# A round opens with its product and two max streams ahead of TensorE's wait for the rows of maxima

## The chip, the cores and the metric

The kernel runs on one core of one Trainium2 chip. The metric is the device time of one execution in microseconds. The kernel before takes 975.52 us (median of three runs, 972.21 to 976.02).

## What is computed

A transformer layer over four batches of 512 tokens of 256 features, in float32. First an attention-free layer with a banded position bias (`xattn`) and its two-layer MLP, then, on the normalised result, two blocks of sixteen attention heads of sixteen features each, mixed by a softmax over their two routing scores, and at last a choice of two experts of eight per batch. The part that this case is about is the attention of the heads:

```python
q = einsum('btd,mdhk->mbhtk', n1, mha_wq) + mha_bq      # m = 2 blocks, h = 16 heads, k = 16 features
kk = einsum('btd,mdhk->mbhtk', n1, mha_wk) + mha_bk
v = einsum('btd,mdhk->mbhtk', n1, mha_wv) + mha_bv
scores = einsum('mbhtk,mbhsk->mbhts', q, kk) / sqrt(16)
attn = softmax(scores, axis=-1)
ctx = einsum('mbhts,mbhsk->mbthk', attn, v)
```

There are 32 heads per batch, each with a 512 x 512 matrix of scores. The softmax is computed with the true maximum of each row taken off ahead of the exponential.

## The kernel before

All four batches go through one program (`batch_row`): batch 0 written out, batches 1 and 2 in a loop, batch 3 written out. Each engine has its own function with its instructions in a fixed order; engines meet by semaphores only. The order of TensorE's work around the change is written out by hand in one loop, lines 1316 to 1365.

**Rounds and steps.** The 32 heads of a batch are taken in 8 rounds (`HT`) of 4 heads (`NJ`). A round has 8 steps (`PER_ROUND`), so a batch has 64 (`STEPS`). The loop variable `s` counts the steps of the scores. A head's scores are computed twice. Twelve steps ahead (`LEAD`, `m = s + 12`) `score_for_max` (L1265) streams the scores of 128 query rows against all keys into one of three banks of PSUM ("a max stream"), and VectorE reduces each to its row maxima (`maxima`, L965). In step `s` itself `score` (L1274) computes the transposed scores, keys on the partitions, into one of three other banks, and ScalarE takes the exponential (L716) into `PROB`. Every step has two halves and so two max streams and two scores, in the order max, score, max, score. Scores of step 0 to 63 exist, max streams for `m` of 0 to 63, so that the last twelve steps have no max stream.

**How the maximum gets into the scores.** The operands of both products are "stacks" in `QS` and `KS` (four slots, the fourth called `QS_lent` and `KS_lent`): parts of q and k, written by DMAs of SyncE (`stack_rounds`, L436), eight per round, for rounds 4 and later behind the last score that used the slot. Two more rows of `QS`, 96 and 97, hold the negated maxima. When the max streams of a round are done, VectorE splits them in two parts (L993, L994), TensorE transposes these (`turn_max`, L1297), VectorE copies them to `max_rows` (L979), and ScalarE issues a DMA of 16 KB that writes them into the stack (`stack_max`, L692), in step 6 of the round before the one that needs them. The scores of the round contract over 98 rows, the max streams over 96: only the scores need the rows of maxima.

**The wait.** At the first step of a round (`s % 8 == 0`, the "opening") TensorE waits for that DMA (L1338), 8 times a batch and 32 times in all. Behind the wait, in the same step, come the product with V of two steps (`value_product`, L1299: four matmuls of 17 columns of weights, 128 x 512 each, every second step from step 6 on, shown as x8 in the profile because each float32 matmul counts twice) and then the two halves. At a round's opening the product is the second half of its block of probabilities and brings no wait of its own. The first opening of a batch (round 0) has no product.

**Other work in the loop.** In step 6 of a round TensorE turns the finished output of the round before (four transposes of C, L1364, behind three waits), in step 4 it turns the maxima. In the last steps of a batch work for the next batch lies between (turns, projections).

Of the kernel before, what the change touches and what calls it, by code (L numbers as in the profile page):

```python
# [54 lines left out]
STEPS = HT * NJ * 2  # L55
PER_ROUND = NJ * 2
# [44 lines left out]
def build(nc, x, ctx_in, g_xattn, g_ffn, wq, bq, wk, bk, wv, bv, wo, bo, pos_bias, gamma, beta, w1, b1,  # L101
# [3 lines left out]
    with stack:  # L105
# [132 lines left out]
        def count(name, per):  # L238
            return Count(sem(name), per)
# [88 lines left out]
        max_stacked = [count(f"max_stacked{s}", 16 * len(range(s, HT, 2))) for s in range(2)]  # L328
# [750 lines left out]
        def _(pe):  # L1079
            def product(dst, lhs, rhs, n):  # L1080

                for k in range(n):
                    a = pe.matmul(dst, lhs(k), rhs(k), start=(k == 0), stop=(k == n - 1))  # L1083
                return a
# [49 lines left out]
            def turn(b, bank, src, made, done):  # L1134

                for h in range(2):
                    turn_half(b, bank, src, made, done, h)

            def project_k(b, i):
                if i == 0:  # L1140
                    pe.wait_ge(embT_made.sem, embT_made.at(b, 2))
                product(PS[:, i, :], lambda k: WK[:, k, i * P:(i + 1) * P], lambda k: embT[:, k, :], ND).then_inc(k_done.sem, 1)

            def project_q(b, i):
                product(PS[:, 2 + i, :], lambda k: WQ[:, k, i * P:(i + 1) * P], lambda k: embT[:, k, :], ND).then_inc(q_done.sem, 1)
# [18 lines left out]
            def batch_row(b, before, after):  # L1164
# [100 lines left out]
                def score_for_max(m, half):  # L1265

                    g, i = m // PER_ROUND, m % PER_ROUND
                    n, t, j, slot = 2 * m + half, 2 * (i % 2) + half, i // 2, g % RING
                    if n >= MAX_BANKS:
                        pe.wait_ge(max_red.sem, max_red.at(b, n - MAX_BANKS + 1))  # L1270
                    pe.matmul(PS[:, n % MAX_BANKS, :], QS[slot][0:ROW_MAX, j, t * P:(t + 1) * P], KS[slot][0:ROW_MAX, j, :],  # L1271
                              start=True, stop=True).then_inc(max_mm.sem, 1)

                def score(s, half):  # L1274

                    r, step, u = s // PER_ROUND, s % PER_ROUND, 2 * s + half
                    j, slot, st = step % NJ, r % RING, 2 * (step // NJ) + half
                    if u < SCORE_BANKS:
                        if SCORE_BANK + u == ROUTE_BANK:
                            pe.wait_ge(logits_made.sem, logits_made.at(b, 1))  # L1280
                        elif SCORE_BANK + u in VALUE_BANKS:
                            pe.wait_ge(mv_copied.sem, mv_copied.at(b, NT))
                        else:
                            pe.wait_ge(qk_lo.sem, qk_lo.at(b, 2 * NJ))
                    else:
                        pe.wait_ge(exped.sem, exped.at(b, u - SCORE_BANKS + 1))
                    pe.matmul(PS[:, SCORE_BANK + u % SCORE_BANKS, :], KS[slot][0:ROWS, j, st * P:(st + 1) * P],  # L1287
                              QS[slot][0:ROWS, j, :], start=True, stop=True).then_inc(scored.sem, 1)

                def turn_max(g):  # L1290

                    pe.wait_ge(max_split.sem, max_split.at(b, g))
                    if g == 1:
                        pe.wait_ge(mv_copied.sem, mv_copied.at(b, 2))
                    if g >= 4:
                        pe.wait_ge(cn_made.sem, cn_made.at(b, g - 3))
                    pe.transpose(PS[0:2 * NT * NJ, 7, 0:P], max_parts[:, (g - 1) % 2, :], ident[:, :]).then_inc(max_turned.sem, 1)  # L1297

                def value_product(blk, half):  # L1299

                    if not 0 <= blk < 2 * HT:
                        return
                    st = 2 * (blk % 2) + half
                    if half == 0:
                        pe.wait_ge(exped.sem, exped.at(b, 2 * NJ * (blk + 1)))
                        if blk == 0:
                            pe.wait_ge(v_ones.sem, v_ones.at(b, 1))
                        if blk % 2 == 0 and blk >= 2:
                            pe.wait_ge(c_copied.sem, c_copied.at(b, blk // 2))
                    for j in range(NJ):  # L1310
                        a = pe.matmul(PS[QUAD * j:QUAD * j + KD + 1, 6, :], V[:, st, HT * j + blk // 2, :],  # L1311
                                      PROB[:, blk % 2, j, half, :], start=(st == 0), stop=(st == NT - 1))
                    if half == 1:
                        a.then_inc(pv_done.sem, 1)

                for s in range(-LEAD, LAST_STEP):
                    m, r = s + LEAD, s // PER_ROUND
                    if after is not None:
                        if s == TURN_STEP:
                            pe.wait_ge(max_red.sem, max_red.at(b, 2 * STEPS))  # L1320
                            turn(after, 0, emb, (emb_made, 1), emb_turned)
                        if s in (PROJECT_STEP, PROJECT_STEP + 2):
                            project_k(after, (s - PROJECT_STEP) // 2)
                        if s in (QUERY_STEP, QUERY_STEP + 2):
                            if s > QUERY_STEP:
                                pe.wait_ge(exped.sem, exped.at(b, 2 * STEPS))
                            project_q(after, (s - QUERY_STEP) // 2)
                    g, i = m // PER_ROUND, m % PER_ROUND
                    if m == PER_ROUND:
                        turn_max(1)  # L1330
                    if m < STEPS and i % (2 if g < 2 else 4) == 0:
                        j = i // 2 if g < 2 else i // 2 + 1
                        pe.wait_ge(stacked[g % RING][j].sem, stacked[g % RING][j].at(b, 4 * 16 * len([r for r in range(g % RING, g + 1, RING) if r < 2 or j % 2])))
                    if m < STEPS and i == 0:
                        if g == LENT:
                            pe.wait_ge(lent_made.sem, lent_made.at(b, 3 * 16))
                    if 0 <= s < STEPS and s % PER_ROUND == 0:
                        pe.wait_ge(max_stacked[r % 2].sem, max_stacked[r % 2].at(b, 16 * (r // 2 + 1)))  # L1338
                    if s >= 2 and s % 2 == 0:
                        value_product((s - 2) // NJ - 1, (s - 2) % NJ // 2)  # L1340
                    for half in range(2):
                        if m < STEPS:
                            score_for_max(m, half)
                        if 0 <= s < STEPS:
                            score(s, half)
                    if 0 <= m < 2 * NJ - EARLY_QK:
                        project_qk(EARLY_QK + m)
                    if VALUE_STEP <= m < VALUE_STEP + ND * NT:
                        values((m - VALUE_STEP) // ND, (m - VALUE_STEP) % ND)
                    if m == ROUTE_STEP:  # L1350

                        pe.wait_ge(sum_wide_made.sem, sum_wide_made.at(b, 1))
                        product(PS[:, ROUTE_BANK, 0:M], lambda k: sum_wide[:, k, :], lambda k: RW[:, k, :], ND).then_inc(route_done.sem, 1)
                    if i == 0 and 2 <= g <= HT:
                        turn_max(g)
                    if s % PER_ROUND == PER_ROUND - 2 and r >= 1:

                        pe.wait_ge(c_copied.sem, c_copied.at(b, r))
                        if r + 1 <= HT:
                            pe.wait_ge(max_copied.sem, max_copied.at(b, min(r + 2, HT)))  # L1360
                        if r >= 2:
                            pe.wait_ge(cn_made.sem, cn_made.at(b, r - 1))
                        for t in range(NT):
                            a = pe.transpose(PS[:, 7, t * P:(t + 1) * P], C[:, (r - 1) % 2, t * P:(t + 1) * P], ident[:, :])  # L1364
                        a.then_inc(c_turned.sem, 1)
# [53 lines left out]
            project_v(0)  # L1419
            turn_ek(0)  # L1420
            batch_row(0, None, 1)
            with pe.Fori(1, B - 1) as b:
                batch_row(b, b - 1, b + 1)
            batch_row(B - 1, B - 2, None)
            spin(LAST_SPIN_BANK, SPINS["sums"])
            route_experts(B - 1)
# [31 lines left out]
```

## Time and profile before

| | |
|---|---|
| median of three runs | 975.52 us (972.21 to 976.02) |
| profiled execution | 974.23 us |
| its span | 972.5 us |
| TensorE busy | 917.9 us, 94% of the span |
| TensorE's weight loads | 541.3 us, 56% |
| VectorE busy | 631.6 us, 65% |
| ScalarE busy | 417.2 us, 43% |
| GpSimd busy | 107.1 us, 11% |
| mean granted TensorE clock | 0.993 |

The profile is that of one execution. Its own time is to be compared with its span, and both with the runs. Busy shares are means over stages with different limits. In the rows, PE is TensorE's matmuls, PEld its weight loads (they run beside the matmuls), DVE VectorE, ACT ScalarE, SPq and ACTq the DMA issues of SyncE and ScalarE. A row of the timeline is: start in us, length in us, engine, line, operation, tiles, count, and in brackets the idle time of the engine in front of it, with what ended it.

### The profile page before, as it was taken

What the parts mean: (1) busy time and instruction counts of PE and PEld (TensorE: products, weight loads), DVE (VectorE), ACT (ScalarE), POOL (GpSimd) and SP (SyncE); (2) the same over time, 40 slices, a digit from 0 to 9 for tenths busy, and PEclk for the clock granted to TensorE, in tenths of its full rate; (3) what the DMA queues carried; (4) which work ended last, traced back from release to release, by engine and by line L of the source; (5) the groups of instructions that cost most, each with busy time, mean ns of one, the idle gap of its engine ahead of it and who ended that gap; (6) DMA issues with size and microseconds to landing.
All of it is one profiled execution on the core that took longest, in us unless ns stands there. A gap on an engine that the chain in (4) does not pass through costs nothing.

```text
span 972.5 us, 12645 instructions
## 1 busy us (share of the span) xinstructions
PE 917.9 (94%) x4133; PEld 541.3 (56%) x4133; DVE 631.6 (65%) x1281; ACT 417.2 (43%) x789; POOL 107.1 (11%) x108
## 2 busy tenths in 40 slices
PE   7898899999999989999899999999999998999988
PEld 3746545445766545554775744544676754554545
DVE  4757788883744598883671678887383468887221
ACT  2110356674321347666212236667331135777420
POOL 6221000000421000000411100000032100000000
PEclk8999999999999999999999999999999999999999
DMA  8201488702200379721120068850220047870020
GB/s 277 59 1 22 75 108 106 108 3 87 87 0 1 78 102 121 86 55 54 37 87 1 25 104 110 105 96 3 87 87 0 1 90 101 117 89 1 2 87 22
DMA packets 43248, 65.21 MB, mean 67 GB/s; under 512 B 9734, under 2 KB 29100, under 8 KB 42924
## 3 DMA queue, kind: packets, MB, share of 16 engines
q1 hardware_dynamic: 41576, 63.81, 36.8%
q8 instruction: 36, 0.59, 0.3%
q10 hardware_dynamic: 1412, 0.53, 0.2%
q14 instruction: 32, 0.26, 0.1%
q0 software_dynamic: 192, 0.01, 0.0%
HBM read 25.99 MB, written 2.10 MB: 29 GB/s over the span
## 4 chain that ended last, share of the span: by engine, by line
PE 70%; DVE 11%; DMA 6%; issue 5%; ACT 4%; SPq 3%; DVEq 0%; POOL 0%; ACTq 0%
PE PS L1083 32%; PE PS L1311 11%; PE PS L1271 10%; PE PS L1287 9%; DVE neg_max L965 4%; DMA QS<-max_rows 3%; PE PS L1383 3%; SPq L436 2%; ACT PROB L716 1%; DMA WO<-in_L_xattn_wo 1%; PE PS L1364 1%; DMA KS<-k_parts 1%; PE PS L1131 1%; PE PS L1372 1%; DVE y_den L886 1%
## 5 line engine op out<-in xcount | busy, mean ns | idle before, releaser
L965 DVE TENSOR_REDUCE neg_max<-PS 128x1 f32<-128x512 f32 x512 | 321.2, 680 | 48.8 <-PE PS L1271 46.4
L716 ACT ACTIVATE PROB<-PS 128x512 f32<-128x512 f32 x512 | 272.1, 600 | 111.7 <-PE PS L1287 110.7
L1271 PE MATMUL PS<-KS,QS 96*128 96x512 f32 x384 | 175.4, 472 | 7.6 <-DMA KS<-k_parts 3.9
L1287 PE MATMUL PS<-QS,KS 98*128 98x512 f32 x384 | 151.8, 402 | 0.8 <-ACT PROB L716 0.8
L1311 PE MATMUL PS<-PROB,V 128*17 128x512 f32 x1024 | 133.8, 598 | 5.7 <-DMA QS<-max_rows 5.0
L1271 PEld LDWEIGHTS PS<-KS,QS 96*128 96x128 f32 x384 | 71.8, 188 | 104.7 <-DVE neg_max L965 79.8
L521 POOL TENSOR_TENSOR rstd<-var_eps,minus_half 128x2 f32<-128x2 f32 (+1 forms) x40 | 32.2, 804 | 670.7 <-DVE var_eps L796 670.7
L1287 PEld LDWEIGHTS PS<-QS,KS 98*128 98x128 f32 x384 | 72.2, 190 | 18.1 <-ACT PROB L716 8.9
L611 ACT ACTIVATE geluT<-PS 128x512 f32<-128x512 f32 x32 | 19.1, 597 | 107.2 <-PE PS L1083 107.2
L1083 PE MATMUL PS<-actT,W 128*128 128x512 f32 x128 | 57.7, 610 | 1.1 <-ACT actT L648 1.1
L1083 PE MATMUL PS<-W,hT 128*128 128x256 f32 x256 | 56.0, 379 | 0.9 <-DVE hT L908 0.9
L1271 PE MATMUL PS<-KS_lent,QS_lent 96*128 96x512 f32 x128 | 55.2, 431 | 0.0
L1083 PEld LDWEIGHTS PS<-W,hT 128*128 128x128 f32 x256 | 48.6, 190 | 9.6 <-issue 3.2
L1287 PE MATMUL PS<-QS_lent,KS_lent 98*128 98x512 f32 x128 | 50.5, 435 | 2.4 <-ACT PROB L716 2.4
L648 ACT ACTIVATE actT<-PS,COLS 128x256 f32<-128x256 f32 x32 | 16.7, 562 | 76.1 <-PE PS L1131 76.1
L1311 PEld LDWEIGHTS PS<-PROB,V 128*17 128x17 f32 x1024 | 17.7, 95 | 54.4 <-issue 31.0
L870 DVE SCALAR_TENSOR_TENSOR X<-PS,out_w,X 128x512 f32<-128x512 f32 x16 | 12.0, 749 | 50.7 <-PE PS L1083 50.7
L1083 PEld LDWEIGHTS PS<-actT,W 128*128 128x128 f32 x128 | 24.6, 194 | 32.1 <-issue 30.5
L1271 PEld LDWEIGHTS PS<-KS_lent,QS_lent 96*128 96x128 f32 x128 | 24.2, 189 | 31.8 <-DVE neg_max L965 27.2
L908 DVE TENSOR_SCALAR hT<-PS,COLS 128x512 f32<-128x512 f32 x16 | 12.0, 750 | 39.5 <-PE PS L1083 39.5
L1287 PEld LDWEIGHTS PS<-QS_lent,KS_lent 98*128 98x128 f32 x128 | 22.7, 189 | 23.5 <-ACT PROB L716 19.3
L1260 PE MATMUL PS<-MWV,actT 128*128 128x512 f32 x64 | 32.7, 591 | 0.0
(166 smaller groups left out, 1204.9 us busy)
## 6 DMA issues: line engine op xcount, KB each, us to landing
W<-in_L_xattn_w SPq DMA_DIRECT2D x8, 1024.0 KB, 7.6
QS<-q_parts SPq DMA_DIRECT2D x64, 128.0 KB, 4.6
KS<-k_parts SPq DMA_DIRECT2D x64, 128.0 KB, 4.9
QS<-q_parts SPq DMA_DIRECT2D x64, 64.0 KB, 2.3
KS<-k_parts SPq DMA_DIRECT2D x64, 64.0 KB, 2.3
QS_lent<-q_parts SPq DMA_DIRECT2D x32, 128.0 KB, 4.8
KS_lent<-k_parts SPq DMA_DIRECT2D x32, 128.0 KB, 4.9
x_in<-in_x SPq DMA_DIRECT2D x4, 512.0 KB, 3.5
```

Source lines behind the costliest of these rows:

```text
L436: sp.dma_start(dst.bitcast(F32), src.bitcast(F32)).then_inc(stacked[r % RING][tiles.stop - 1].sem, 16)
L521: nc.gpsimd.tensor_tensor(rstd[:, h, 0:w], var_eps[:, h, 0:w], minus_half[:, 0:w], ALU.pow).then_inc(done.sem, 1)
L611: act.activation(geluT[:, i, :], PS[:, 6 + i % 2, :], ACT.Gelu).then_inc(gelu_made.sem, 1)
L648: a = act.activation(dst[:, i, h * HW:(h + 1) * HW], PS[:, bank + h, i * HW:(i + 1) * HW], ACT.Identity, scale=col(scale, i), bias=col(bia ...
L716: act.activation(PROB[:, blk % 2, s % NJ, half, :], PS[:, SCORE_BANK + u % SCORE_BANKS, :], ACT.Exp, scale=KD ** -0.5).then_inc(exped.sem, 1)
L965: nc.vector.tensor_reduce(neg_max[:, g % 2, c:c + 1], PS[:, n % MAX_BANKS, :], AX.X, ALU.max, negate=True).then_inc(max_red.sem, 1)
L1083: a = pe.matmul(dst, lhs(k), rhs(k), start=(k == 0), stop=(k == n - 1))
L1260: a = pe.matmul(PS[:, VALUE_BANKS[t], :], actT[:, k, t * P:(t + 1) * P], MWV[:, k, :, :].rearrange("p m d -> p (m d)"), start=(k == 0), st ...
L1271: pe.matmul(PS[:, n % MAX_BANKS, :], QS[slot][0:ROW_MAX, j, t * P:(t + 1) * P], KS[slot][0:ROW_MAX, j, :], start=True, stop=True).then_inc ...
L1287: pe.matmul(PS[:, SCORE_BANK + u % SCORE_BANKS, :], KS[slot][0:ROWS, j, st * P:(st + 1) * P], QS[slot][0:ROWS, j, :], start=True, stop=Tru ...
L1311: a = pe.matmul(PS[QUAD * j:QUAD * j + KD + 1, 6, :], V[:, st, HT * j + blk // 2, :], PROB[:, blk % 2, j, half, :], start=(st == 0), stop= ...
L1383: a = pe.matmul(PS[:, t, 0:D], ctxT[:, j, t * P:(t + 1) * P], MWO[:, j, :], start=(j == 0), stop=(j == NJ - 1))
```

## The change

At an opening the product with V is issued first, then the two max streams of the step (where there are any), then the wait for the rows of maxima, and then the two scores. In all other steps the order stays: product, max, score, max, score. No instruction is added or dropped.

```diff
--- before.py
+++ after.py
@@ -1334,12 +1334,16 @@
                     if m < STEPS and i == 0:
                         if g == LENT:
                             pe.wait_ge(lent_made.sem, lent_made.at(b, 3 * 16))
-                    if 0 <= s < STEPS and s % PER_ROUND == 0:
-                        pe.wait_ge(max_stacked[r % 2].sem, max_stacked[r % 2].at(b, 16 * (r // 2 + 1)))
                     if s >= 2 and s % 2 == 0:
                         value_product((s - 2) // NJ - 1, (s - 2) % NJ // 2)
+                    opens = 0 <= s < STEPS and s % PER_ROUND == 0
+                    if opens:
+                        for half in range(2):
+                            if m < STEPS:
+                                score_for_max(m, half)
+                        pe.wait_ge(max_stacked[r % 2].sem, max_stacked[r % 2].at(b, 16 * (r // 2 + 1)))
                     for half in range(2):
-                        if m < STEPS:
+                        if m < STEPS and not opens:
                             score_for_max(m, half)
                         if 0 <= s < STEPS:
                             score(s, half)
```

## Rows read from the trace of the kernel before

**Rows 1.** The page: the chain that ended last, share of the span by line.

```profile
PE PS L1083 32%; PE PS L1311 11%; PE PS L1271 10%; PE PS L1287 9%; DVE neg_max L965 4%; DMA QS<-max_rows 3%; PE PS L1383 3%; SPq L436 2%; ACT PROB L716 1%; DMA WO<-in_L_xattn_wo 1%; PE PS L1364 1%; DMA KS<-k_parts 1%; PE PS L1131 1%; PE PS L1372 1%; DVE y_den L886 1%
```

**Rows 2.** Windows: us; busy PE, PEld, DVE, ACT, POOL; clock; DMA share; GB/s. One round.

```profile
392.70:405.40 12.70, 12.70 (x73) 6.70 (x69) 11.05 (x22) 9.01 (x18) 0.00 (x0) 1.00 0.73 85
```

**Rows 3.** Timeline of weight loads, of products with V alone (L1311).

```profile
134.26 0.13 PEld L1311 LDWEIGHTS PS<-PROB,V 128*17 128x17 f32 x8 [0.35 <-issue]
137.94 0.16 PEld L1311 LDWEIGHTS PS<-PROB,V 128*17 128x17 f32 x8 [0.99 <-issue]
...
388.83 0.13 PEld L1311 LDWEIGHTS PS<-PROB,V 128*17 128x17 f32 x8 [0.36 <-ACT PROB L716]
392.33 0.13 PEld L1311 LDWEIGHTS PS<-PROB,V 128*17 128x17 f32 x8 [0.36 <-issue]
395.38 0.13 PEld L1311 LDWEIGHTS PS<-PROB,V 128*17 128x17 f32 x8 [0.36 <-ACT PROB L716]
...
414.39 0.13 PEld L1311 LDWEIGHTS PS<-PROB,V 128*17 128x17 f32 x8 [0.37 <-ACT PROB L716]
418.38 0.16 PEld L1311 LDWEIGHTS PS<-PROB,V 128*17 128x17 f32 x8 [0.86 <-issue]
...
645.28 0.13 PEld L1311 LDWEIGHTS PS<-PROB,V 128*17 128x17 f32 x8 [0.37 <-ACT PROB L716]
649.61 0.16 PEld L1311 LDWEIGHTS PS<-PROB,V 128*17 128x17 f32 x8 [1.20 <-issue]
...
834.84 0.13 PEld L1311 LDWEIGHTS PS<-PROB,V 128*17 128x17 f32 x8 [0.37 <-ACT PROB L716]
838.43 0.16 PEld L1311 LDWEIGHTS PS<-PROB,V 128*17 128x17 f32 x8 [0.48 <-issue]
```

**Rows 4.** Line L692, the DMA of maxima: who waited for it, us, times.

```profile
  PE PS L1311: 5.7, 10
```

**Rows 5.** Timeline, opening of round 5, batch 1.

```profile
418.41 1.05 PE L1311 MATMUL PS<-PROB,V 128*17 128x512 f32 x8 [0.46 <-DMA QS<-max_rows]
...
419.39 0.50 PE L1271 MATMUL PS<-KS,QS 96*128 96x512 f32 x1
...
419.73 0.40 PE L1287 MATMUL PS<-QS,KS 98*128 98x512 f32 x1
...
419.97 0.40 PE L1271 MATMUL PS<-KS,QS 96*128 96x512 f32 x1
...
420.24 2.07 ACT L716 ACTIVATE PROB<-PS 128x512 f32<-128x512 f32 x4 [1.64 <-PE PS L1287]
...
420.91 0.19 PEld L1287 LDWEIGHTS PS<-QS,KS 98*128 98x128 f32 x1
...
421.14 0.40 PE L1287 MATMUL PS<-QS,KS 98*128 98x512 f32 x1
...
421.47 0.13 PEld L1311 LDWEIGHTS PS<-PROB,V 128*17 128x17 f32 x8 [0.37 <-ACT PROB L716]
```

**Rows 6.** Timeline, opening of round 3, batch 1: VectorE.

```profile
393.86 1.29 DVE L965 TENSOR_REDUCE neg_max<-PS 128x1 f32<-128x512 f32 x2 [0.82 <-PE PS L1271]
```

**Rows 7.** Timeline, round 0, batch 1: a max stream's weight load.

```profile
357.42 0.19 PEld L1271 LDWEIGHTS PS<-KS,QS 96*128 96x128 f32 x1 [0.30 <-DVE neg_max L965]
```

**Rows 8.** Timeline, end of batch 3: scores without max streams.

```profile
902.43 2.06 ACT L716 ACTIVATE PROB<-PS 128x512 f32<-128x512 f32 x4 [0.53 <-PE PS L1287]
903.08 0.19 PEld L1287 LDWEIGHTS PS<-QS_lent,KS_lent 98*128 98x128 f32 x1 [0.66 <-ACT PROB L716]
...
903.50 0.13 PEld L1311 LDWEIGHTS PS<-PROB,V 128*17 128x17 f32 x8 [0.24 <-ACT PROB L716]
```

**Rows 9.** Timeline: weight loads of the transposes of C, ahead of round 3, batch 1.

```profile
390.63 0.60 PEld L1364 LDWEIGHTS PS<-ident,C 128*128 128x128 f32 x4
```

**Rows 10.** Windows, from the issue of the maxima to the opening: rounds 3 and 5.

```profile
388.90:392.30 3.40, 3.40 (x21) 1.89 (x20) 2.80 (x5) 2.07 (x5) 0.00 (x0) 1.00 0.50 60
414.50:418.40 3.90, 3.44 (x20) 1.87 (x17) 3.31 (x6) 2.57 (x6) 0.00 (x0) 1.00 0.74 180
```

## The prediction

> **What bounds the kernel now.** I read the page first: TensorE is busy for 94% of the span (the table above), and the chain of waits gives it most of its lines; among them stands a DMA, `QS<-max_rows`, with 3% of the span, the transfer that the moved wait is for [rows 1]. Only the stretch in which rounds overlap is touched (four batches, eight rounds each), so I read that stretch next. In a whole round of 12.70 us TensorE is busy for all of it, VectorE for 11.05 and ScalarE for 9.01 [rows 2]: what sets the pace is TensorE's queue, and time in which that queue stands still is lost, unless VectorE, with 1.65 us of slack a round, becomes the bound (I check that below).
>
> The reader is to see in the weight loads of the products with V how regular this is: they follow each other by 3.05 us (392.33 to 395.38); the pair of steps ahead of an opening, with its four transposes of C, takes 3.50 (388.83 to 392.33; the on-time ones of rounds 2 to 6 lie at 3.47 to 3.52, I use 3.49) [rows 3]. Against these two the openings are measured. Batch 0, round 1 comes 3.68 us after its predecessor (no transposes there yet, so 3.06 would do: 0.62 late); batch 1, round 5 comes after 3.99 (3.49 would do: 0.50 late); batch 2, round 5, after 4.33, the latest of all (0.84); and the last late one, batch 3, round 2, after 3.59 (0.10) [rows 3]. I did this for all 28 openings that have a product: round 1 is late in all four batches (0.62, 0.69, 0.58, 0.64), round 2 in three (0.33, 0.46, 0.10), round 3 in one (0.72), round 5 in three (0.73, 0.50, 0.84); the other 17 are on time. These eleven sum to 6.2 us. TensorE's own idle time in front of products that the transfer released is 5.7 us, in 10 places [rows 4]; the two agree. I take 6.2, because the distance between products is what the batch is made of, and keep 5.7 as the lower end of what can be won.
>
> **Change, part by part.** It adds no instruction, no wait and no DMA. It moves one wait on TensorE, at 32 openings.
>
> *Product with V ahead of the wait.* The wait now stands in front of a product that needs no row of maxima. Behind it the first max stream starts 0.98 us later (418.41 to 419.39) [rows 5].
>
> *Two max streams ahead of the wait.* The next two streams start at 419.73 and 419.97; the weights of a stream are loaded one stream ahead, so the first score's load, in the third slot, would stand at 419.73, 1.32 us after the product's start [rows 5]. The cover is thus 1.3 us and the longest stall 0.84: all eleven go. What is late next? The second max stream needs the bank whose reduction is two back. At the on-time opening of 392.33 VectorE had finished everything 0.82 us before it began the new round's reduction at 393.86, so at 393.04, ahead of both streams [rows 6]. The later max streams keep their slots (fifth and seventh of eight). VectorE sees no stream later than before, so I cost this at nothing; were the cover gone, each stream would cost VectorE's 0.65 us (1.29 for two) instead of TensorE's 0.24 [rows 5, 6].
>
> *Openings without a gain.* Round 0 has no product and runs at VectorE's pace (each max stream's load stands 0.30 us idle for a reduction [rows 7], and three score banks are empty): two max streams ahead of two scores change nothing there. Round 7 has no max stream left; it was on time in every batch. That leaves rounds 1 to 6, 24 openings, with the new order max, max, score, score, max, score, max, score, against max, score four times before.
>
> *The cost: the first score sits one slot later.* There are three score banks, so the fourth score of the group waits for the exponential of the first. In the old order the first score starts at 419.73, its exponential at 420.24 (0.51 later), and the fourth's weights load at 420.91, its stream at 421.14, the next product at 421.47 [rows 5]. What ScalarE needs can be read at the end of the batch, where there are only scores: exponential at 902.43, the fourth's load, released by it, at 903.08 (0.65 later), next product 0.42 after that load, at 903.50 [rows 8]. So the loop needs 0.51 + 0.65 = 1.16 us from stream to load, and the old order gave it 1.18: it just fits. In the new order the first score starts at 419.97, its exponential at 420.48, and the fourth's load can't stand before 421.13, where 420.91 was its turn: 0.22 late. Most of that is not lost, since a load that waited has its stream at once behind it: the product follows at 421.13 + 0.42 = 421.55 instead of 421.47, 0.08 us. Bounds: 0 (the load's prefetch absorbs it all) and 0.22 (all passed on). I take 0.08, the one that the end-of-batch rows give: 24 x 0.08 = 1.9 us; ends 0 and 5.3. The delay doesn't pile up: ScalarE needs 2.06 us for four exponentials [rows 8] and has 3.05.
>
> *Two waits on one score.* The first score now waits for the rows and for its bank. The transposes of C carry three waits each time, and their loads still follow without idle time in front [rows 9]: nothing, where the waits are met. Bounds: 0 and one unhidden weight load, 0.19 us x 24 = 4.6 us; the row next to it says 0, and I take that.
>
> *The transfer itself.* ScalarE issues it at step 6 of a round, behind the same exponentials as before, some 3.4 us ahead of an on-time opening (the two stretches of rows 10 run from there to the opening); SyncE's eight transfers of the next stack are gated by the last score of the round before, which is untouched. In the late opening the DMA engines were busy for 0.74 of the 3.9 us before it, in the on-time one for 0.50 of 3.4 [rows 10]: load makes the rows late. The Trainium skill says of this, in "DMA: Bandwidth & Descriptors", section "Queues, rings and completion order", that each DMA engine alternates between the queues that have work, packet by packet, and that a semaphore's increment lands only after every earlier write of that engine, across queues. Those two rows agree with it, no more; if it is the whole story, an opening that comes earlier finds more of SyncE's backlog ahead of its rows. That is the fourth case below.
>
> **Sum.** 6.2 - 1.9 = 4.3 us won. The profiled execution took 974.23 us (span 972.5 and 1.7 around it), so 969.9 by its own time. It lies 1.3 under the median of the three runs, 975.52, from which the same sum gives 971.2. I state 970.6 between them, 0.5% below the median.
>
> **Rivals.**
> 1. *The exponential's loop costs nothing.* For it: 0.22 late at a load that is hidden behind 0.23 of another stream. Against it: the 0.42 from load to product at the end of the batch. Then 6.2 us are won: 968.0 to 969.3, say 968.7.
> 2. *The loop takes it all back.* The full 0.22 per opening, 5.3 us of 6.2: 974.0. For it: the loop had only 0.02 us to spare; against it: the same 0.42.
> 3. *Slower.* The first score loses its prefetch (0.19, the double wait) and its exponential is later by that too, so that the fourth's load is late by 0.41 and passes all of it on: 24 x 0.41 = 9.8 us, less 6.2: +3.6 on 975.5, 979.1; with one more stream slot (0.23) of loss, 984. It happens in rounds 1 to 6 of every batch, in openings that were on time too, and the whole change is slower than before from 6.2/24 = 0.26 us per opening. Against it: the transposes' three waits without a gap.
> 4. *The rows come later still.* Removing 1.3 us of stall from rounds 1 and 2 moves later issues into SyncE's backlog; beyond 1.3 us of lateness the wait stalls again. Eleven openings late by 1.6 would give 11 x 0.3 = 3.3 us back: 974.5. Against it: the longest lateness here is 0.84, and most openings are on time.
> 5. *The stall was not the path.* If VectorE were the bound behind it, the time would return there: 975.5. Against it: 0.82 us of VectorE's idle time at an on-time opening.
>
> **How the numbers follow.** Forecast 0.48; rival 1 0.20; rival 2 0.12; rival 3 0.07; rival 4 0.06; rival 5 0.07. Half a per cent (4.9 us, about what a measurement of this kernel can tell from no change) puts the line at 970.6: rival 1 and half of the forecast are faster, 0.44; rivals 2, 4, 5 and the other half are the same, 0.49; rival 3 is slower, 0.07. The range of 8 in 10 goes from 967.5 (all 6.2 us and a run as quick as the quickest) to 975.5 (rivals 2, 4 and 5 in it). The likeliest case alone has 969 to 972.5.
>
> **What would show it.** In the profile after: no idle time of TensorE in front of products with V from `max_rows`; `QS<-max_rows` gone from the chain or small; all openings 3.5 to 3.6 us after the product before (3.1 for round 1), and the product *behind* an opening 3.13 instead of 3.05 after it; VectorE's reductions unchanged. The forecast is wrong if that last distance is 3.05 (rival 1), 3.27 (rival 2) or 3.4 and more (rival 3), or if idle time stands in front of the opening's first score with a DMA as its releaser (rival 4).

## The result

The changed kernel takes 967.25 us (median of nine runs, 965.89 to 969.84), the kernel before 972.86 us in nine runs (970.29 to 976.02; the three known when the prediction was made had a median of 975.52). The ratio is 0.9936, with a 95% interval of 0.9919 to 0.9953: 0.64% faster, 5.6 us by the medians. The forecast was 970.6, 4.3 us won; the range ended at 967.5, so the time lies 0.25 us under it.

The page of the changed kernel, where it answers to the table and to [rows 1]: the span, TensorE's line, the shares of the chain.

```profile
span 965.6 us, 12657 instructions
...
PE 918.1 (95%) x4133; PEld 542.2 (56%) x4133; DVE 633.0 (66%) x1281; ACT 414.9 (43%) x789; POOL 107.0 (11%) x108
...
PE 75%; DVE 11%; issue 5%; ACT 3%; SPq 3%; DMA 2%; DVEq 0%; POOL 0%; ACTq 0%
...
L1311 PE MATMUL PS<-PROB,V 128*17 128x512 f32 x1024 | 133.9, 598 | 0.0
```

Busy times are close to those of before (ScalarE 2.3 us less, VectorE 1.4 more). The transfer `QS<-max_rows` had 3% of the chain in [rows 1] and is no longer among its lines; the products with V have no idle time in front of them (last column 0.0), where [rows 4] had 5.7 us.

Weight loads of products with V in the changed kernel, at the openings of [rows 3]:

```profile
133.77 0.13 PEld L1311 LDWEIGHTS PS<-PROB,V 128*17 128x17 f32 x8 [0.37 <-issue]
136.84 0.13 PEld L1311 LDWEIGHTS PS<-PROB,V 128*17 128x17 f32 x8 [0.37 <-issue]
...
388.95 0.13 PEld L1311 LDWEIGHTS PS<-PROB,V 128*17 128x17 f32 x8 [0.36 <-issue]
392.10 0.13 PEld L1311 LDWEIGHTS PS<-PROB,V 128*17 128x17 f32 x8 [0.24 <-issue]
...
411.18 0.13 PEld L1311 LDWEIGHTS PS<-PROB,V 128*17 128x17 f32 x8 [0.37 <-ACT PROB L716]
414.66 0.13 PEld L1311 LDWEIGHTS PS<-PROB,V 128*17 128x17 f32 x8 [0.36 <-issue]
...
639.54 0.13 PEld L1311 LDWEIGHTS PS<-PROB,V 128*17 128x17 f32 x8 [0.37 <-ACT PROB L716]
643.03 0.13 PEld L1311 LDWEIGHTS PS<-PROB,V 128*17 128x17 f32 x8 [0.36 <-issue]
```

Round 1 of batch 0 now follows its predecessor after 3.07 us (3.68 in [rows 3]), round 5 of batch 1 after 3.48 (3.99), round 5 of batch 2 after 3.49 (4.33). All 28 openings are on time: the 6.2 us are gone. The price shows behind the opening: 388.95 to 392.10 is 3.15, where [rows 3] had 3.05 in the same place. It is there in rounds 1 to 6 of batches 1 and 2 (3.14 to 3.16, 12 places, 1.05 us in all) and not in batches 0 and 3 (3.06 to 3.08).

The mechanism can be seen in round 6 of batch 1 and, below it, in round 6 of batch 0: rows of TensorE and ScalarE in the changed kernel, those between left out.

```profile
427.55 1.05 PE L1311 MATMUL PS<-PROB,V 128*17 128x512 f32 x8
...
428.53 0.73 PE L1271 MATMUL PS<-KS_lent,QS_lent 96*128 96x512 f32 x2
...
429.10 0.63 PE L1287 MATMUL PS<-QS,KS 98*128 98x512 f32 x2
...
429.61 1.57 ACT L716 ACTIVATE PROB<-PS 128x512 f32<-128x512 f32 x3 [1.34 <-PE PS L1287]
...
430.26 0.19 PEld L1287 LDWEIGHTS PS<-QS,KS 98*128 98x128 f32 x1 [0.26 <-ACT PROB L716]
...
430.69 0.13 PEld L1311 LDWEIGHTS PS<-PROB,V 128*17 128x17 f32 x8 [0.24 <-ACT PROB L716]
```

```profile
200.71 1.05 PE L1311 MATMUL PS<-PROB,V 128*17 128x512 f32 x8
...
201.69 0.73 PE L1271 MATMUL PS<-KS_lent,QS_lent 96*128 96x512 f32 x2
...
202.26 0.63 PE L1287 MATMUL PS<-QS,KS 98*128 98x512 f32 x2
...
202.69 2.06 ACT L716 ACTIVATE PROB<-PS 128x512 f32<-128x512 f32 x4 [1.26 <-PE PS L1287]
...
203.34 0.19 PEld L1287 LDWEIGHTS PS<-QS,KS 98*128 98x128 f32 x1 [0.18 <-ACT PROB L716]
...
203.77 0.13 PEld L1311 LDWEIGHTS PS<-PROB,V 128*17 128x17 f32 x8 [0.25 <-ACT PROB L716]
```

Product, two max streams, two scores, in both. In batch 1 the exponential starts 0.51 us after the first score and the fourth score's load stands 0.65 after that, as computed from [rows 5] and [rows 8]. In batch 0 it starts after 0.43: the load comes 1.08 after the score instead of 1.16. Seen from the product, the fourth score's load stands at 2.71 in batch 1 and at 2.63 in batch 0, where the old order had 2.50 [rows 5]; the next product follows the load by 0.43 in both. So in batch 0 the load is late too, by 0.13, but the next product (203.77, 3.06 after the one before) is not.

The profiled spans differ by 6.9 us, more than 6.2 less 1.05. The largest piece of the rest, 1.5 us, lies between batches 1 and 2, outside the change. Windows of the kernel before, then of the changed one (columns as in [rows 2]), around the same work:

```profile
479.00:484.50 5.50, 3.06 (x20) 2.77 (x20) 3.30 (x3) 1.27 (x5) 5.50 (x7) 1.00 0.03 7
484.50:488.50 4.00, 4.00 (x18) 4.00 (x19) 2.32 (x11) 0.39 (x2) 1.98 (x1) 0.57 0.02 4
```

```profile
476.00:480.80 4.80, 4.25 (x19) 3.75 (x19) 3.32 (x3) 0.17 (x3) 4.80 (x6) 0.69 0.03 7
480.80:483.60 2.80, 2.80 (x19) 2.80 (x20) 1.12 (x8) 0.96 (x3) 2.14 (x1) 0.92 0.00 0
```

TensorE had idled before (2.29 us in front of 479.96, 2.36 us at the same place of the changed kernel), and some microseconds later the granted clock was at its lower level (1.2 GHz) for a while. In the kernel before that stretch begins behind a wait of 1.48 us for VectorE and lies on 4.00 us of solid work (mean clock 0.57). In the changed kernel it comes ahead of that wait (mean clock 0.69 in the first window), and the slower products only fill it: the wait is gone. The same work takes 8.55 us in the one (479.96 to 488.51) and 7.02 in the other. The repeated profile of the changed kernel (the first experiment below) has the stretch behind a wait of 1.53 us again, and its batch 2 begins 1.5 us later (first product 590.02 against 588.54). So the piece belongs to the single execution, not to the change.

### The profile page after: what moved, and what is told of

Read it like the earlier page. It is cut to its first block, busy times and chain, and to the rows that moved or that the text cites. A ratio compares the mean times of both kernels' runs of the same rounds, so it can differ in the third digit from the quotient of the medians.

```text
span 965.6 us, 12657 instructions
## 1 busy us (share of the span) xinstructions
PE 918.1 (95%) x4133; PEld 542.2 (56%) x4133; DVE 633.0 (66%) x1281; ACT 414.9 (43%) x789; POOL 107.0 (11%) x108
## 4 chain that ended last, share of the span: by engine, by line
PE 75%; DVE 11%; issue 5%; ACT 3%; SPq 3%; DMA 2%; DVEq 0%; POOL 0%; ACTq 0%
PE PS L1083 32%; PE PS L1311 12%; PE PS L1271 12%; PE PS L1287 11%; DVE neg_max L965 4%; PE PS L1387 3%; SPq L436 2%; PE PS L1368 1%; DMA WO<-in_L_xattn_wo 1%; DMA KS<-k_parts 1%; PE PS L1131 1%; PE PS L1376 1%; ACT PROB L716 1%; DVE y_den L886 1%; ACT n2T L648 1%
## 5 line engine op out<-in xcount | busy, mean ns | idle before, releaser
L1271 PE MATMUL PS<-KS,QS 96*128 96x512 f32 x384 | 172.1, 471 | 8.3 <-DMA KS<-k_parts 4.3
L1287 PE MATMUL PS<-QS,KS 98*128 98x512 f32 x384 | 149.0, 404 | 0.8 <-ACT PROB L716 0.8
L1311 PE MATMUL PS<-PROB,V 128*17 128x512 f32 x1024 | 133.9, 598 | 0.0
L1311 PEld LDWEIGHTS PS<-PROB,V 128*17 128x17 f32 x1024 | 17.4, 95 | 45.2 <-issue 28.1
L1083 PE MATMUL PS<-actT,MWQ 128*128 128x512 f32 (+1 forms) x76 | 31.6, 539 | 1.4 <-ACT actT L648 1.4
```

## The experiments

All stood beside runs of the kernel before on the same chip, whose medians were 972.4 to 972.6 us. Each variant has one trace. "Late" means what it means in the prediction: the distance of an opening's product from the one before it, less 3.06 us in round 1 and 3.49 in rounds 2 to 6 (2.59 in round 7).

**Which part wins, and what the order costs.** First the changed kernel again:

> The changed kernel itself, as the mark for the three beside it. Theory (the stall under the cover, less a late fourth score in the loop batches 1 and 2): 5.2 us faster than before, about 967.6 if before is 972.9. Every opening's product follows its predecessor on time (3.47 to 3.52, 3.06 for round 1); the product behind an opening comes after 3.14 us in batches 1 and 2 and 3.06 in 0 and 3. Rival (something besides the stall was won, since the profiled spans differ by 6.9): 6.5 us or more.

967.05 us, ratio 0.994 (0.9924 to 0.9956), 5.4 us won, where the theory had 5.2 and its rival 6.5 or more. The openings of its trace are on time, the product behind them comes after 3.14 to 3.16 us in batches 1 and 2 and 3.06 to 3.08 in 0 and 3.

```diff
-                    if opens:
-                        for half in range(2):
-                            if m < STEPS:
-                                score_for_max(m, half)
-                        pe.wait_ge(max_stacked...)
                     for half in range(2):
-                        if m < STEPS and not opens:
+                        if m < STEPS:
                             score_for_max(m, half)
+                        if opens and half == 0:
+                            pe.wait_ge(max_stacked...)
                         if 0 <= s < STEPS:
```

> Order at an opening: product, max, wait, score, max, score; only the place of the wait is new, the order of the streams is that of before. Theory: the cover is about 1.1 us, more than the longest stall (0.84), so all 6.2 us are won, and the first score keeps its slot, so the 0.09 us per opening of batches 1 and 2 are not paid: 1.0 us faster than the changed kernel, 6.2 faster than before; the product behind an opening after 3.05 us in all batches. Rival (the 0.09 us come from the score's two waits and not from its slot): 3.14 stays in batches 1 and 2 and the time is that of the changed kernel.

One max stream ahead of the wait: 965.45 us, ratio 0.9935 (0.9917 to 0.9953). The product behind the opening of round 5, batch 1:

```profile
413.53 0.13 PEld L1311 LDWEIGHTS PS<-PROB,V 128*17 128x17 f32 x8 [0.37 <-issue]
416.57 0.13 PEld L1311 LDWEIGHTS PS<-PROB,V 128*17 128x17 f32 x8 [0.36 <-ACT PROB L716]
```

3.04 us, and 3.04 to 3.08 at all 24. The first score has two waits here too, so the 0.09 us come from its slot and not from its second wait: rival 3's double wait is out. The median is 1.6 us under that of the changed kernel, where 1.0 was expected; the intervals of the two overlap, so the trace and not the time carries this.

> The wait stays in front of the product as before; only the streams of an opening are reordered: product, max, max, score, score. Theory: stalls stay (about 6 us in all) and the 12 openings of batches 1 and 2 in rounds 1 to 6 lose 0.09 each: 1.0 us slower than before, within its noise; the product behind an opening after 3.14 in batches 1 and 2. Rival (the new order itself wins, VectorE fed earlier): several us faster than before.

Edit: the wait goes back in front of the product, the order max, max, score, score stays. 973.81 us, ratio 1.0014 (1.0002 to 1.0027): 1.4 us slower than before, 1.0 expected. Around the opening of round 5, batch 1:

```profile
413.25 0.13 PEld L1311 LDWEIGHTS PS<-PROB,V 128*17 128x17 f32 x8 [0.37 <-ACT PROB L716]
417.79 0.16 PEld L1311 LDWEIGHTS PS<-PROB,V 128*17 128x17 f32 x8 [1.41 <-issue]
420.96 0.13 PEld L1311 LDWEIGHTS PS<-PROB,V 128*17 128x17 f32 x8 [0.24 <-ACT PROB L716]
```

The stall stands (4.54 where 3.49 would do), and the product behind comes 3.17 later; in batches 1 and 2 it is 3.14 to 3.18 everywhere. The order wins nothing by itself; in the trace it costs. How much of the 1.4 us is its cost is less sure: the stalls of this trace sum to 6.8 us and not to 6.2, so part of it can be theirs.

> Order at an opening: product, wait, max, score, max, score: only the product goes ahead. Theory: the product covers 0.98 us, still more than the longest stall seen (0.84): 6.2 us faster than before, like the order with one max stream ahead. Rival (the transfers are often later than in the one trace, or come later when openings come earlier): idle time in front of the first max stream with the transfer as releaser, 1 to 3 us slower than the order with one max stream ahead.

Edit: product, wait, then max, score, max, score. 965.78 us, ratio 0.9927 (0.9911 to 0.9943), 6.6 us won by the medians. All openings are on time (3.04 to 3.07 in round 1, 3.47 to 3.51 in rounds 2 to 6), the product behind is at 3.04 to 3.07. In this trace the product alone covers every stall.

**How long the cover is.** In the kernel before, in the changed one and in the one with a single max stream ahead, the transfer of the maxima is issued one step later. `stack_max` in the diff is ScalarE's DMA.

```diff
-                    if i == PER_ROUND - 2 and r + 1 < HT:
+                    if i == PER_ROUND - 1 and r + 1 < HT:
                         stack_max(r + 1)
```

> The kernel before, but ScalarE issues the transfer of the maxima of rounds 1 to 7 one step later, in step 7 instead of 6, that is about 2.8 us later at the same place of TensorE's queue. Mark for the next two: every opening of rounds 1 to 7 is now late, on-time ones by 2.8 less their spare time (unknown, under 0.9), so 2 to 3.6 us each; 28 openings, 55 to 80 us slower than before.

1028.75 us, ratio 1.0572 (1.0544 to 1.0600): 56 us slower, at the low end. The opening of round 3, batch 1, on time in the kernel before: issue of the transfer, TensorE's product, and the window between the two (columns as in [rows 2]):

```profile
412.25 0.62 ACTq L692 DMA_DIRECT2D QS_lent<-max_rows  x1
414.61 0.16 PEld L1311 LDWEIGHTS PS<-PROB,V 128*17 128x17 f32 x8 [1.47 <-issue]
414.64 1.05 PE L1311 MATMUL PS<-PROB,V 128*17 128x512 f32 x8 [1.07 <-DMA QS_lent<-max_rows]
```

```profile
412.25:414.61 2.36, 1.32 (x8) 0.80 (x6) 1.85 (x3) 1.68 (x4) 0.00 (x0) 1.00 0.02 7
```

From issue to product 2.36 us, with the DMA engines busy for 0.02 of it: the transfer's own time where the queues are calm. The 56 us came about otherwise than expected. The openings of rounds 2 to 7 became late by only 1.0 to 2.3 us (2 to 3.6 expected), round 1 by 4.7 to 4.8, and in round 1 of every batch and round 5 of batches 0 to 2 the product behind the opening is late as well, by 1.3 to 2.5, which I had not foreseen. In round 1 the rows took 5.5 to 5.7 us from issue to product; in batch 1 the DMA engines were busy for 0.92 of that time. Why they had that much to do there was not looked into.

> The changed kernel with the transfer one step later. Theory: the new place of the wait covers 1.3 us of lateness (0.98 for the product, 0.34 to the second max stream's slot), at round 7 only the product's 0.98. So 24 x 1.3 + 4 x 1.0 = 35 us faster than the kernel before with the same delay, less 1.0 to 1.9 for the late fourth score. Rival (the gain is not cover but order): the same few us as between the changed kernel and the one before, 5 to 6.

990.04 us, ratio 1.0181 (1.0156 to 1.0207), 38.7 us faster than the kernel before with the same delay; 35 was expected, 5 to 6 by the rival. The rival is out, but that the sum comes near 35 is in part luck. In the two traces, whose spans lie 45 us apart, rounds 2, 3, 4 and 6 win about 1.0 us per opening, their whole lateness and less than the cover of 1.3, some 16 us in all; rounds 1 and 5, where the kernel before loses far more than expected, win some 26. In batch 3, rounds 2 to 6 the product behind the opening is at 3.07 to 3.08, as if there were no delay.

> Product and one max stream ahead of the wait, transfer one step later. Theory: cover 1.1 us instead of 1.3 (the first score's load stands one stream earlier), so slower than the changed kernel with the same delay by about 24 x 0.23 = 5.5 us, less the ring's 1 us: 4 to 5. This is the one price of the quicker order. Rival (both cover the same): no difference.

989.16 us, ratio 1.0166 (1.0130 to 1.0202): no difference to two max streams, where 4 to 5 us were expected. The delay made on-time openings late by 1.1 us, and that still fits under both covers; it could not tell them apart. So the same two variants once more, with the transfer between the two halves of step 7:

```diff
                             act.activation(PROB[...], PS[...], ACT.Exp, ...).then_inc(exped.sem, 1)
+                            if i == PER_ROUND - 1 and half == 0 and r + 1 < HT:
+                                stack_max(r + 1)
```

> The changed kernel, with the transfer of the maxima issued between the two halves of step 7, about 0.5 us later than in the step-late variant. There on-time openings became late by 1.1 us in the old order (2.36 us from issue to the product) and both new orders hid it all, so the cover could not be told. Now about 1.6 us. Theory (cover 1.32): openings of rounds 2 to 6 show 0.3 us of wait in front of the first score, 20 x 0.3 = 6 us more than the step-late variant plus 0.5 at rounds 1 and 7, 8 x 0.5 = 4: about 1000 us. Rival (the cover is larger): no wait in rounds 2 to 6.

> Product and one max stream ahead, transfer between the halves of step 7. Theory (cover 1.08, one stream slot of 0.23 to 0.24 less): 0.5 us of wait in rounds 2 to 6, 20 x 0.23 = 4.6 us slower than two max streams with the same delay, less what the ring costs there. Rival (both cover the same): no difference.

1003.46 us (ratio 1.0315, 1.0282 to 1.0348) with two max streams ahead, 1010.41 us (1.0389, 1.0359 to 1.0420) with one: 6.9 us between them, 4.6 expected. The wait shows where the change has put it, in front of the first score; round 6 of batch 1 with two max streams ahead:

```profile
441.73 0.62 ACTq L692 DMA_DIRECT2D QS<-max_rows  x1
442.09 0.13 PEld L1311 LDWEIGHTS PS<-PROB,V 128*17 128x17 f32 x8 [0.37 <-issue]
444.08 0.30 PEld L1287 LDWEIGHTS PS<-QS,KS 98*128 98x128 f32 x2 [0.71 <-DMA QS<-max_rows]
```

Issue to first score 2.35 us, 1.99 after the product. In batch 3, rounds 2 to 6, where nothing else is late, the loss can be read off. The product of round 4's opening, the first score's load and the product behind, with two max streams and then with one:

```profile
891.20 0.13 PEld L1311 LDWEIGHTS PS<-PROB,V 128*17 128x17 f32 x8 [0.37 <-issue]
...
893.08 0.30 PEld L1287 LDWEIGHTS PS<-QS,KS 98*128 98x128 f32 x2 [0.60 <-DMA QS<-max_rows]
...
894.70 0.13 PEld L1311 LDWEIGHTS PS<-PROB,V 128*17 128x17 f32 x8 [0.24 <-ACT PROB L714]
```

```profile
894.23 0.13 PEld L1311 LDWEIGHTS PS<-PROB,V 128*17 128x17 f32 x8 [0.37 <-issue]
...
896.11 0.19 PEld L1287 LDWEIGHTS PS<-QS,KS 98*128 98x128 f32 x1 [0.71 <-DMA QS<-max_rows]
...
897.96 0.13 PEld L1311 LDWEIGHTS PS<-PROB,V 128*17 128x17 f32 x8 [0.37 <-ACT PROB L714]
```

3.50 and 3.73 against 3.06 without a delay: 0.44 and 0.67 us lost, 0.23 apart, one stream's slot. The rows came 1.88 to 1.89 us after the product in both, so the cover is about 1.45 us with two max streams, against the 1.32 of the prediction, and about 1.2 with one, against 1.08. Of the 6.9 us between the two variants the traces have 3.4 in rounds 2 to 6 and 2.6 in round 1; the cover is read from the rows and not from this total.

**Why the rows are late.** First the stack transfers of rounds 2, 4, 5 and 6 are halved (`...` stands for lines left out). The scores of those rounds are computed from old data, so this variant's output is not the layer's.

```diff
+                    few = r >= 2 and r % RING != LENT
...
+                        k = k[:, :, 0:T]
...
+                        q = (q[:, :, 0:T] if few else q).broadcast_to(n)
```

> The kernel before, but SyncE's stack transfers of rounds 2, 4, 5 and 6 move only half of their bytes (the second tile of each pair is left out, so the scores of those rounds use old data). Theory (load on the DMA engines makes the rows of maxima late): the openings of rounds 2, 3 and 5 lose most of their lateness (3 to 4 us of 6.2), since they wait behind less. Rival (the transfer is late by its own latency): the same eleven openings are late by the same amounts. Round 1, whose opening has no transposes ahead of it and so comes 0.4 us earlier, tells how much is left by that alone.

971.92 us, ratio 0.9993 (0.9977 to 1.0009). Round 2 of batch 1, in the kernel before and then here:

```profile
375.74 0.13 PEld L1311 LDWEIGHTS PS<-PROB,V 128*17 128x17 f32 x8 [0.37 <-ACT PROB L716]
379.56 0.13 PEld L1311 LDWEIGHTS PS<-PROB,V 128*17 128x17 f32 x8 [0.71 <-DMA QS<-max_rows]
```

```profile
373.82 0.13 PEld L1317 LDWEIGHTS PS<-PROB,V 128*17 128x17 f32 x8 [0.37 <-ACT PROB L722]
377.30 0.13 PEld L1317 LDWEIGHTS PS<-PROB,V 128*17 128x17 f32 x8 [0.36 <-issue]
```

3.82 before, 3.48 here. In the trace rounds 2 and 3 are on time in all four batches (3.47 to 3.52), so 1.6 of the 6.2 us are gone. Round 1 (0.53 to 0.69 late) and round 5 of batches 0 to 2 (0.68, 0.55, 0.58) stay. The rival is out for rounds 2 and 3; the time itself does not resolve 1.6 us.

Next the loads for the following batch are held back:

```diff
                     sp.wait_ge(res2_made.sem, res2_made.at(b, 1))
+                    sp.sem_inc(wait_carrier, 1)
+                    sp.wait_ge(scored.sem, scored.at(b, 2 * PER_ROUND * 5 + 1))
                     load_context(after)
```

> The kernel before, with the loads of the next batch's context and x held back until the first score of round 5. Halving the stacks left round 5 late (0.68, 0.55, 0.58) in the three batches that have a successor and not in the last. Theory (these 512 KB loads stand in front of round 5's rows): round 5 on time in all batches, about 2 us won, rounds 1 to 3 late as before. Rival: round 5 stays late, or round 6 is late instead by as much.

970.01 us, ratio 0.9973 (0.9958 to 0.9987), 2.6 us faster than before. Round 5 of batch 1:

```profile
412.18 0.13 PEld L1313 LDWEIGHTS PS<-PROB,V 128*17 128x17 f32 x8 [0.37 <-ACT PROB L718]
415.66 0.13 PEld L1313 LDWEIGHTS PS<-PROB,V 128*17 128x17 f32 x8 [0.36 <-issue]
```

3.48, and the same in batch 2, where [rows 3] had 3.99 and 4.33; batch 0 has 3.49, and round 6 is not late instead. The stalls of this trace sum to 3.2 us where the kernel before had 6.2. Round 5 gave back 2.1 of that. The other 0.9 lie in rounds 1 to 3, which this edit does not touch, and not always to the better (round 2 of batch 2 is on time, round 2 of batch 3 is 0.22 late instead of 0.10): the lateness of a single opening changes from one execution to the next.

So two causes of the stall are shown: the stacks in rounds 2 and 3, the next batch's loads in round 5. Round 1 is only argued. Without transposes ahead of it the opening comes 2.9 to 3.0 us after the issue, while the transfer took 3.5 to 3.6. But a calm transfer, with its 2.36 us, would be in time there too; in the kernel before the DMA engines were busy for 0.69 of the 3.63 us from issue to product of round 1, batch 1:

```profile
362.83:366.46 3.63, 3.02 (x16) 1.45 (x12) 3.36 (x6) 2.57 (x6) 0.00 (x0) 1.00 0.69 76
```

SyncE issues the stack of round 3 in that time, one of those that the halving left whole. No run held it back.

**Why only the looped batches pay.** Edit: `for b in range(1, B - 1)` in place of the hardware loop, on every engine, in the changed kernel.

> The changed kernel with batches 1 and 2 written out instead of looped, on all engines. In the changed kernel the exponential starts 0.51 us after the first score in batches 1 and 2 and 0.43 after it in batches 0 and 3, and only 1 and 2 pay 0.09 per opening. Theory (waits against a register's value in the loop make that 0.08): here 0.43 in all four batches, the product behind an opening after 3.07 instead of 3.15 in batches 1 and 2, 1.0 us won there. Rival (it is a property of those batches, such as the next batch's transfers): 3.15 stays. The total may move by more than that, since every loop wait is gone.

961.35 us, ratio 0.9888 (0.9858 to 0.9917), 11.2 us faster than the kernel before. Round 5 of batch 1:

```profile
412.27 0.13 PEld L1311 LDWEIGHTS PS<-PROB,V 128*17 128x17 f32 x8 [0.36 <-issue]
415.34 0.13 PEld L1311 LDWEIGHTS PS<-PROB,V 128*17 128x17 f32 x8 [0.24 <-ACT PROB L716]
```

3.07 us, and 3.06 to 3.08 at eleven of the twelve openings of batches 1 and 2. The load is still released by the exponential (0.24, not 0.37, of idle time), but early enough. The exponential starts 0.43 to 0.44 us after the first score there, as in batches 0 and 3. The twelfth, round 2 of batch 1, has another cause, as have two in batch 0 (3.18 and 3.20); product, first score's load, next product:

```profile
373.71 0.13 PEld L1311 LDWEIGHTS PS<-PROB,V 128*17 128x17 f32 x8 [0.37 <-issue]
375.43 0.30 PEld L1287 LDWEIGHTS PS<-QS,KS 98*128 98x128 f32 x2 [0.43 <-DMA QS<-max_rows]
377.04 0.13 PEld L1311 LDWEIGHTS PS<-PROB,V 128*17 128x17 f32 x8 [0.24 <-ACT PROB L716]
```

Here the rows of maxima came 1.72 us after the product, where [rows 3] have 0.84 at most, and the first score waits again: 0.27 us. In the two openings of batch 0 they came after 1.56 and 1.58, and 0.12 and 0.14 us were lost. All three give the cover of about 1.45 us again. This is rival 4 in small. For the 0.08 us the loop is the cause, the batches are not. How its waits cost 0.08 us was not measured by itself. The other 4.7 us that it won over the changed kernel lie outside the rounds, most of them between the batches; I have not divided them up.

## Why the prediction was wrong where it was

| step | predicted | measured |
|---|---|---|
| stall in front of 11 openings removed | 6.2 us | 6.2 us, all 28 on time |
| cover | 1.3 us | about 1.45 |
| time from which the gain is taken off | 974.9 us | 972.86 us |
| late fourth score, per opening | 0.08 us | 0.09 in batches 1 and 2, 0.01 in 0 and 3 |
| openings that pay | 24 | 12 |
| sum of that cost | 1.9 us | 1.05 us |
| two waits on one score | 0 | 0 |
| won | 4.3 us | 5.2 by the products' distances, 5.6 by the medians |

*Gain.* Right in mechanism and size. The place of the wait is all of it: with the product alone ahead 6.6 us are won, with the new order and the old place 1.4 are lost.

*The steps that failed* are two terms of the sum that had the wrong size; what wins and what costs was right. The time came out 3.35 us under the forecast of 970.6.

The larger term is the starting point. I took the gain off 974.9, between the profiled execution and the median of three runs. Nine runs gave 972.86: 2.0 us of the miss. From there 4.3 us would give 968.6, and 5.2 us 967.7.

The other term is "24 x 0.08". Its size per opening was right for the openings it was read from: [rows 5] are of batch 1. I multiplied it over all four batches without looking at the same three rows in batch 0, where the loop from the first score to the fourth's load is 1.08 us and not 1.16. There the load is 0.13 us late instead of 0.21, and the 0.43 from it to the next product end at 3.06, where the old order had the product anyway. So 12 openings pay and not 24: 1.05 us instead of 1.9, 0.85 us of the miss. The last 0.4 lie between the 5.2 us of the distances and the 5.6 of the medians, both inside the interval of the ratio (4.6 to 7.9 us won).

*The range.* Its low end does not follow from its own words. "All 6.2 us and a run as quick as the quickest" is 972.21 - 6.2 = 966.0; 967.5 takes the 6.2 off 973.7, above the quickest of three runs that lay 3.8 us apart. With 966.0, or with 6.2 us off 972.86 (966.7), the measured time lies inside. A range in absolute time needs the spread of the baseline in it.

*Rivals.* Rival 1 (the exponential's loop costs nothing) holds in batches 0 and 3, the forecast in 1 and 2. Rivals 2 and 3 are out (3.15 and not 3.27 or more; with one max stream ahead the score's two waits are free). Rival 4 did not appear in the two traces of the changed kernel; with the batches written out it cost 0.12 to 0.27 us at three openings. The Trainium skill ("DMA: Bandwidth & Descriptors", section "Queues, rings and completion order") says that each DMA engine takes turns between the queues that have work, and that a semaphore's increment lands only behind every earlier write of that engine, across its queues. Either could make the rows late when SyncE's queue has work. The halved stacks and the held-back loads agree that other transfers make them late, by 0.1 to 0.8 us per opening in [rows 3]; no run here tells the two apart. Rival 5 is out: what left the stall came out in the time.

*Smaller points.* "VectorE sees no stream later" held: its busy time is 633.0 us against 631.6, and at the opening of round 6 its reductions start 1.5 us after the product (429.06 against 427.55), as in round 3 of the kernel before (393.86 against 392.33). "3.13 behind an opening" was 3.15.

## What to carry to other kernels

Put a wait directly in front of the first instruction that needs what it waits for, but move the instructions around it as little as possible: here one product ahead covered every stall of its trace, and the second max stream lengthened a three-bank loop that had 0.02 us to spare. What a further stream buys is cover, 0.23 us of it, and it can be wanted: with the batches written out the rows came 1.56 to 1.72 us after the product at three openings, more than the 0.98 of the product alone. Measure a stall as the distance between equal pieces of work in each round, and read each duration in every copy of the code (looped and written out) before multiplying it. Find out what makes the awaited transfer late as well: holding back two loads won 2.6 us without touching TensorE's queue.

## What the runs showed of the hardware

- The same exponential starts 0.51 us after its score in the batches of a hardware loop and 0.43 after it in written-out code; with the looped batches written out it is 0.43 to 0.44 there too.
- A weight load 0.21 us late delayed what came behind its stream by only 0.09 us, and one 0.13 us late by nothing that could be seen (0.01).
- A 16 KB transfer within SBUF took 2.36 us from issue to the waiting matmul when the DMA engines were busy for 0.02 of that time, 4.2 us at the worst opening of the kernel before (0.78 busy), and 5.5 to 5.7 us in round 1 when it was issued a step later.
- Between batches 1 and 2 TensorE's clock was at its lower level for some microseconds, a little after an idle time of 2.2 to 2.4 us; whether that fell on work or ahead of a wait made 1.5 us between two executions.
